# Criss-cross attention with whitening: the store of v behind the next tile's first high part, and the column split in twelve pieces

### What is the reference?

```python
q = jnp.einsum('nchw,oc->nohw', x, wq) + bq[None, :, None, None]   # x: (8, 512, 96, 96) f32, q and k: 64 channels
k = jnp.einsum('nchw,oc->nohw', x, wk) + bk[None, :, None, None]
v = jnp.einsum('nchw,oc->nohw', x, wv) + bv[None, :, None, None]
e_row = jnp.einsum('ncyx,ncyi->niyx', q, k)
e_col = jnp.einsum('ncyx,ncix->niyx', q, k)        # diagonal set to -1e30
attn = jax.nn.softmax(jnp.concatenate([e_row, e_col], axis=1), axis=1)
out = einsum('niyx,ncyi->ncyx', a_row, v) + einsum('niyx,ncix->ncyx', a_col, v)
x = gamma * out + x
# then whitening: mean, covariance of each group of 16 channels over all images,
# Cholesky factor, inverse, and dec = Linv @ (x - mean)
```

### What does the change do?

On ScalarE, in each tile t the wait for VectorE and the store of v of tile t-1 are moved behind the first high part of tile t+1. The six pieces of the second split, 16 columns each, become twelve of eight columns: of the two pieces in a tile, ScalarE does the first ahead of that high part, and the second where the whole piece stood; VectorE does both rests one after the other, where it did the one. The counts of the semaphores follow. The keys are moved by DMA in six pieces as before.

```diff
-                def qk_part(i, o=0):
-                    if o == 1:
-                        act.wait_ge(lines_ready, n * LINES + (2 * i + 2))
-                    nc.scalar.activation(qk_piece(qk_hi, i), raw_piece(o, i), ACT.Identity, scale=qk_up).then_inc(qk_high, 1)
+                def qk_part(i):
+                    nc.scalar.activation(row_piece(qk_hi, i), row_piece(qk_raw, i), ACT.Identity, scale=qk_up).then_inc(qk_high, 1)
+
+                def qk_col_part(g):
+                    act.wait_ge(lines_ready, n * LINES + (g + 1))
+                    nc.scalar.activation(col_piece(qk_hi, g), raw_cols[:, g * R:(g + 1) * R, :],
+                                         ACT.Identity, scale=qk_up).then_inc(qk_high, 1)
...
                     c = t - C_SPLIT
                     if late is not None:
                         exponentials(late + 1)
+                    if 0 <= c < QP:
+                        qk_col_part(2 * c)
+                    if t + 1 < NT:
+                        high_part(t + 1, 0)
                     store_v(t - 1)
...
                     if t - E_FIRST < 2:
                         qk_part(t - E_FIRST + 4)
-                    if t + 1 < NT:
-                        high_part(t + 1, 0)
                     if e is not None:
                         exponentials(e)
...
                     if 0 <= c < QP:
-                        qk_part(c, 1)
+                        qk_col_part(2 * c + 1)
                     if 0 < c <= QP:
                         move_low(c - 1, 1)
...
+                def qk_col_rest(g):
+                    dve.wait_ge(qk_high, n * (QP + NG) + (QP + g + 1))
+                    nc.vector.scalar_tensor_tensor(col_piece(qk_lo, g), raw_cols[:, g * R:(g + 1) * R, :], qk_up,
+                                                   col_piece(qk_hi, g), ALU.mult, ALU.subtract).then_inc(qk_low, 1)
...
                     if 0 <= t - C_SPLIT < QP:
-                        qk_rest(t - C_SPLIT, 1)
+                        qk_col_rest(2 * (t - C_SPLIT))
+                        qk_col_rest(2 * (t - C_SPLIT) + 1)
```

More of the change, by code:

```diff
@@ L150, in criss_cross_whitening_kernel, with row_piece, col_piece @@
         raw_cols = qk_raw.rearrange("p (y x) -> p x y", x=W)
[L152 to L157, removed]
+        def row_piece(part, i):
+            return part[:, i * PX:(i + 1) * PX]
+        def col_piece(part, i):
+            return part[:, i * R * H:(i + 1) * R * H].rearrange("p (l j) -> p l j", j=H)
         def qk_line(part, l):
@@ L526, in move_high @@
                 def move_high(i, o=0):
-                    act.wait_ge(qk_high, n * (2 * QP) + (o * QP + i + 1))
+                    act.wait_ge(qk_high, n * (QP + NG) + (QP + 2 * i + 2 if o else i + 1))
                     move(i, qk_hi, k_hi)
                 def move_low(i, o=0):
-                    act.wait_ge(qk_low, n * (2 * QP) + (o * QP + i + 1))
+                    act.wait_ge(qk_low, n * (QP + NG) + (QP + 2 * i + 2 if o else i + 1))
                     move(i, qk_lo, k_lo)
@@ L705, in line_sum, with qk_rest @@
                                             AX.X, ALU.add).then_inc(sums_done, 1)
[L707 to L710, removed]
+                def qk_rest(i):
+                    dve.wait_ge(qk_high, n * (QP + NG) + (i + 1))
+                    nc.vector.scalar_tensor_tensor(row_piece(qk_lo, i), row_piece(qk_raw, i), qk_up,
+                                                   row_piece(qk_hi, i), ALU.mult, ALU.subtract).then_inc(qk_low, 1)
+                def qk_col_rest(g):
+                    dve.wait_ge(qk_high, n * (QP + NG) + (QP + g + 1))
+                    nc.vector.scalar_tensor_tensor(col_piece(qk_lo, g), raw_cols[:, g * R:(g + 1) * R, :], qk_up,
+                                                   col_piece(qk_hi, g), ALU.mult, ALU.subtract).then_inc(qk_low, 1)
                 def turned_low(i):
@@ L924, in energies @@
                     if e % SUB == 0:
-                        pe.wait_ge(qk_low, n * (2 * QP) + (e // SUB + 1))
+                        pe.wait_ge(qk_low, n * (QP + NG) + (QP + g + 2 if o else e // SUB + 1))
                         pe.wait_ge(keys_moved[g // SUB], n * 64 + (o * 32 + 32))
```

### Where does the old version spend its time?

The page is one execution under the profiler, slowest core; times in us unless marked ns, Lnnn a source line. Parts: engine busy times, 40 slices in busy tenths (PEclk is TensorE's granted clock), DMA queues, the critical chain, the costliest instruction groups (busy, mean ns, idle before and its releaser), DMA issues.

```text
span 5445.3 us, 97912 instructions
## 1 busy us (share of the span) xinstructions
PE 4735.9 (87%) x41538; PEld 3741.1 (69%) x41538; DVE 3159.6 (58%) x3927; ACT 2209.5 (41%) x2895; POOL 1362.2 (25%) x1067
## 2 busy tenths in 40 slices
PE   8987999789988998799989998899889997687776
PEld 5777777776778677777777677867777777543333
DVE  6645774567556754577457755675557645533333
ACT  3543355235523453335523552345333542233332
POOL 1640056003710263005500471026301550000000
PEclk9998999899998999799989998899989998799999
DMA  6579857995799668985799569966897579699999
GB/s 224 183 211 290 277 154 224 277 301 166 219 241 289 214 201 210 277 274 154 220 279 305 154 216 245 288 215 206 221 291 259 168 217 282 211 403 428 427 428 406
DMA packets 862336, 1395.92 MB, mean 256 GB/s; under 512 B 42544, under 2 KB 731216, under 8 KB 830160
## 3 DMA queue, kind: packets, MB, share of 16 engines
q1 hardware_dynamic: 647536, 898.83, 57.7%
q10 hardware_dynamic: 214368, 490.83, 24.2%
HBM read 898.21 MB, written 453.55 MB: 248 GB/s over the span
## 4 chain that ended last, share of the span: by engine, by line
PE 49%; DMA 29%; POOL 7%; ACT 6%; DVE 5%; SPq 2%; issue 2%; ACTq 0%; DVEq 0%
PE pair L919 17%; DMA att<-y_dram 10%; PE bank L950 9%; PE pair L993 8%; DMA vbuf<-v_dram 8%; DMA xs<-v_dram 7%; POOL xs L414 4%; PE misc L1013 3%; POOL pbuf L428 3%; ACT qk L521 3%; DVE qk L709 2%; DMA xt<-v_dram 2%; PE bank L1003 2%; ACT xs L475 2%; PE bank L942 2%
## 5 line engine op out<-in xcount | busy, mean ns | idle before, releaser
L919 PE MATMUL pair<-wv_hi,xs 128*128 128x512 f32 x4608 | 1571.2, 406 | 99.4 <-POOL xs L414 93.8
L414 POOL TENSOR_TENSOR xs<-xt,xs 128x512 fp32r<-128x512 f32 x576 | 884.9, 1537 | 3064.1 <-ACT xs L475 3063.5
L811 DVE SCALAR_TENSOR_TENSOR qk<-pair,cst,qk 128x768 f32<-128x768 f32 x768 | 781.4, 1018 | 729.3 <-PE pair L993 727.7
L919 PEld LDWEIGHTS pair<-wv_hi,xs 128*128 128x128 f32 x4608 | 880.0, 191 | 322.7 <-POOL xs L414 91.2
L919 PE MATMUL pair<-wv_lo,xs 128*128 128x512 f32 x2304 | 914.3, 397 | 0.0
L679 DVE SCALAR_TENSOR_TENSOR vbuf<-pair,cst,vbuf 128x512 f16<-128x512 f32 x576 | 405.4, 745 | 600.1 <-ACT vbuf L482 600.1
L475 ACT CAST xs<-xt 128x512 fp32r<-128x512 f32 x576 | 378.8, 659 | 782.1 <-PE pair L919 611.0
L609 ACT ACTIVATE ytr<-bank,cst 128x512 f16<-128x512 f32 x384 | 262.6, 686 | 1007.6 <-PE bank L1003 512.8
L993 PE MATMUL pair<-att,vbuf 96*128 96x96 f16 x6144 | 350.1, 222 | 179.2 <-DMA vbuf<-v_dram 178.1
L880 DVE TENSOR_SCALAR att<-pair,cst 128x384 f32<-128x384 f32 x384 | 237.3, 618 | 459.7 <-PE pair L1041 459.7
L950 PE MATMUL bank<-att,wqk 128*128 128x384 f32 x1536 | 500.4, 487 | 0.0
(11 more groups left out here) (138 smaller groups left out, 6439.6 us busy)
## 6 DMA issues: line engine op xcount, KB each, us to landing
att<-x SPq DMA_DIRECT2D x192, 768.0 KB, 6.3
xt<-x SPq DMA_DIRECT2D x288, 512.0 KB, 4.2
v_dram<-vbuf ACTq DMA_DIRECT2D x288, 512.0 KB, 5.2
qk<-x SPq DMA_DIRECT2D x192, 768.0 KB, 10.7
y_dram<-qk ACTq DMA_DIRECT2D x192, 768.0 KB, 8.4
out<-att ACTq DMA_DIRECT2D x128, 1152.0 KB, 18.7
att<-y_dram SPq DMA_DIRECT2D x120, 1152.0 KB, 18.1
xt<-v_dram SPq DMA_DIRECT2D x256, 384.0 KB, 9.2
```

What stands on the lines that cost most here:

```text
L414: pool.tensor_tensor(xs[:, q, 1, :, :], xt[:, t % 2, :, q::SUB], xs[:, q, 0, :, :].bitcast(F32), ALU.subtract).then_inc(xs_lo, 1)
L811: nc.vector.scalar_tensor_tensor(dst, part, v_down, dst, ALU.mult, ALU.add).then_inc(pair_free, 1)
L919: last = nc.tensor.matmul(pair[:, t % 2, q, :], lhs, rhs, start=i == 0, stop=i == len(terms) - 1)
```

### What were the times without the change?

| what | value |
|---|---|
| time, median of 3 | 5433.53 us |
| profiled execution: time, span | 5447.07 us, 5445.3 us |
| mean granted clock of TensorE | 0.94 |
| TensorE matmul busy | 4735.9 us (87%) |
| VectorE busy | 3159.6 us (58%) |
| ScalarE busy | 2209.5 us (41%) |
| GpSimd busy | 1362.2 us (25%) |
| split piece of q and k on ScalarE, L521, 96 of them, median | 2.30 us |
| its rest on VectorE, L709, 96 of them, median | 2.70 us |
| high part of v on ScalarE, L482, in the tiles looked at | 1.1 us |
| second high part of x in those tiles, L475 | 0.64 to 0.66 us |

### Did it help?

Run time went down by 0.9%.

The changed kernel took 5387.07 us, median of 4 runs (5382.94 to 5394.72), beside 5434.86 us (5433.3 to 5444.62, 4 runs) before. The ratio is 0.991, with a 95% interval of 0.9893 to 0.9927. That is 48 us less, where 66 us less were forecast; the time lies inside the range.

What follows compares the result with a forecast made beforehand. A loop over ScalarE and VectorE, not TensorE, was taken to bound the projection beside the second split. 8.4 and 0.5 make 8.9 us an image, times eight 71 us, less a few for the clock: 5367 us, range 5335 to 5405.

Steps and rivals of the forecast that it cites:

- the stretch is bound by a loop over ScalarE and VectorE, closed by the store's wait, and not by TensorE: Value projection beside the second split: TensorE works 5.84 us, idles 2.66 us; the loop gives a period of 8.50 us.
- GpSimd's low part held while VectorE runs the rest: Tiles of the second split: GpSimd's low part takes 3.45 us while VectorE runs its 2.93 us rest.
- the change cuts the loop twice: Second split: first high part no longer behind the store's wait; split pieces and rests half as long, about 1.5 us.
- The idle time left: Tiles without energies: VectorE still holds GpSimd up to 1.5 us at a time, counted as 0.5 us idle per tile.
- some 6.4 us a tile: Four tiles without energies: each falls from 8.5 to about 6.4 us, together 8.4 us an image.
- VectorE is heavier in tiles 6 and 7: First two tiles of the split, with row energies: heavier on VectorE, so only 0.5 us gained from both together.
- ScalarE's work in a tile: Tiles of the split: 3.16 + 0.66 + 0.64 + 1.1, some 5.6 us, under TensorE's 5.84 us.
- The clock: A stretch may run at a lower granted clock when TensorE no longer pauses: a few us taken off the gain.
- the store's move gives nothing elsewhere: Outside the second split: TensorE itself releases the high part, so moving the store gains nothing.

### Why was the prediction right in direction and range, and too large in size?

**The main cause.** The kernel became faster because the column split (the second splitting of q and k, in the steps called tiles 6 to 11: ScalarE makes a piece's high part, VectorE its rest, the low part) is done in pieces half as long, so that VectorE's rest of the first half runs beside ScalarE's second half. With the twelve pieces alone, both left where the whole piece had been and the store where it was, the kernel took 5394.12 us beside 5442.06 us before (ratio 0.9914, 0.9888 to 0.994), an outcome that can't be told from that of the full change (5387.07 beside 5434.86, 0.991, 0.9893 to 0.9927). In the four tiles 8 to 11, summed over the eight images, the stretch went from 296.5 to 259.3 us with the short pieces alone, and to 252.1 us with the full change. With the short pieces alone one tile went from 8.50 us, high part to high part, to 7.39 us: the first rest starts 1.42 us earlier, and the two take 0.31 us more than one whole.

**That the stretch is bound by a loop over ScalarE and VectorE, closed by the store's wait, and not by TensorE: right.** Before, high part, split piece, rest, low part of v and store add up to the 8.50 us of a tile, 0.56 + 3.20 + 2.85 + 1.43 + 0.46, without a gap and without GpSimd, and the second units of the tiles followed each other after 8.5 us also where TensorE ran one of them at the low clock. TensorE's idle time for GpSimd's low part was 93.8 us before and 49.6 us after, and 44.4 of the 53.6 us that the profiled executions differ by up to the end of the last image lie in tiles 8 to 11. The forecast had GpSimd's low part held while VectorE runs the rest, and that is right too: a low part took 3.45 us behind a whole rest, 2.14 us behind the end of a short one, and 1.31 us when free. Two short rests back to back held it for 3.00 us in one place, nearly like a whole one; in another it got in between them and took 1.97 us. The Trainium skill names this shared port pair on its page "SBUF — State Buffer", section "Who interferes with whom"; the traces agree with it.

**That the change cuts the loop twice, by the store's move and by the halving: wrong in size for the move.** The prediction named both and gave neither the smaller part. The store's move alone took the first high part out of the loop (7.9 us a tile in place of 8.5) and won 10.1 us in tiles 8 to 11 (5424.14 beside 5444.09 us, 0.9951), and on top of the short pieces with the first of them ahead of the store it won 0.6 us there (252.7 to 252.1 us). Putting the first half piece ahead of the store's wait won 6.6 us more than leaving both behind it (259.3 to 252.7): in the second image tiles 10 and 11 took 13.4 us in place of 16.1, but tiles 8 and 9 took 17.5 us in place of 16.1. With six whole pieces in the new order the stretch took 287.2 us and the kernel 5427.91 beside 5444.09 us (0.9963). What went wrong was to follow the first high part, on which the store's wait is written, and not the second: before the change every wait of TensorE in tiles 8 to 11 stood before the second unit of a tile, whose high part comes behind the whole split piece on ScalarE. Moving the first one up leaves the whole piece behind the store's wait.

**The idle time left, forecast at 0.5 us a tile, 2 us an image: mis-sized, and the main reason for the smaller gain.** Measured, the waits left in an image were 0.9, 1.2, 2.8 and 0.8 us, together 5.7 us, and the stretch fell by 5.6 us an image and not by 8.4. The forecast of some 6.4 us a tile holds for tiles 10 and 11 of the second image, which took 6.5 and 6.9 us (the latter with some 1.1 us of energies before tile 12), and fails for tiles 8 and 9, which took 8.0 and 10.2 us. The prediction noted that VectorE is heavier in tiles 6 and 7 but took off the gain of those two tiles alone. Those tiles are no longer than before (122.5 us before and after); the arrears are paid in tiles 8 and 9. When the four rests of tiles 6 and 7 were cut to one column in eight, the gaps of tiles 8 to 11 fell from 41.5 to 17.4 us over the eight images, the stretch to 221.7 us and the kernel to 5347.23 us (one run). A smaller term was short as well: ScalarE's work in a tile, forecast at some 5.6 us with pieces of half the length, is 5.85 us with the 1.72 us that a short piece takes, no longer under TensorE's 5.84 us.

**The clock, forecast as a loss of a few us: right in sign, for another reason.** The forecast was a lower clock where TensorE no longer pauses. The trace shows the low one of the two clock levels, 1.2 in place of 2.4 GHz, right behind pauses. In the changed kernel, for example, two matmuls took 0.62 us ahead of the wait of 2.75 us and 1.05 us behind it:

```profile
733.76 0.62 PE L929 MATMUL pair<-wv_hi,xs 128*128 128x512 f32 x2
...
738.95 1.05 PE L929 MATMUL pair<-wv_hi,xs 128*128 128x512 f32 x2
```

Before, 16 units of these tiles ran for a part at the low clock, each right behind a wait of 2.6 to 4.1 us. Where a further tile of the stretch followed, 14 times, they cost nothing, since the loop over ScalarE and VectorE set the pace and the slow unit only filled TensorE's idle time. The two at the end of tile 11 made their images 1.5 us longer. After, 8 units ran so, seven of them right behind the wait of 2.7 to 2.8 us, and the eighth as the next unit, and now they lengthen the stretch: the image without one took 30.0 us, the others 31.6 and 32.5 us. Worked out from these times, the low clock cost an estimated 3 us before and 12 us after, so that some 9 us of the gain were lost to it. That the units' own time fell from 217.6 to 201.5 us over the eight images can therefore not be counted as a part of the gain. With rests of one tensor input on VectorE, where the longest wait was 0.6 us, there was no slow unit at all.

**That the store's move gives nothing elsewhere: wrong by 6.6 us.** Tile 20 went from 6.44 to 5.58 us in the second image, since the first high part is no longer behind the wait for the factors, and tiles 18 to 22 from 239.4 to 232.8 us. The kernels with the first high part ahead of the store took 231.2 to 233.6 us there, those without 238.1 to 239.4. Against this tiles 23 to 35 went from 767.1 to 772.6 us; no experiment looked at why, and the other kernels lie between 768.2 and 772.1 us. That the forecast came as near as 20 us owes some luck to these 6.6 us, which it had put at nothing; it would lie in its range without them too.

**What stays open.** The aggregation differs by 5.4 us in the two traces, but kernels with the same code there took from 1969.6 to 1989.5 us, so this says nothing of the change. Why tiles 8 and 9 took 18.2 us with the new order and 16.1 us with the old one, both with short pieces, was not tested. What the traces show is that VectorE's two rests took 4.07 and 4.08 us in tiles 6 and 7 with the new order, held by GpSimd, and 3.13 and 3.04 us with the old one.

### What carries over to other kernels?

Where one engine makes a piece and the next one reworks it, and both sit in a loop with other work, halving the piece shortens the loop even if nothing is moved, by somewhat less than half of the second engine's time (here by 1.11 us, where the rest took 2.93 us); look for this before the order is changed. When a unit waits, follow the very instruction that it waits for back through its engine's queue, not its sister with the visible semaphore. Work that an engine can't finish in its heavy tiles shows as idle time in the light tiles behind them, so price a stretch together with what comes before it. And add the loop up from start to start before anything is made of the engine that a wait names: TensorE waited for GpSimd here, but GpSimd was not in the loop that set the pace, and neither was TensorE's clock until the loop had been shortened.

### What was not expected of the hardware?

A VectorE multiplication with one tensor input and a scalar (0.96 us for 128x768, f32 to f16) still held GpSimd up: a low part beside two of them took 2.26 us in place of 1.31, and the pair 2.81 us in place of twice 0.96. The same page of the Trainium skill says that such an instruction can enter a mode that takes the shared pair too; that these were in that mode is not shown here, but the lengthening is.

The granted clock fell within a stretch that is dense with matmuls. In tiles 8 to 11 of the second image its mean was 0.91 before, with waits of TensorE up to 4.0 us, 0.95 after, with waits up to 2.75 us, and 1.00 with the one-input rests, with waits up to 0.6 us. In the changed kernel the unit behind the wait of 2.7 to 2.8 us took 4.6 us in place of 3.0 in six of the eight images and 5.5 us in one, so there the wait cost more than itself. Before, where another loop set the pace, the slow units cost nothing but for the two at the end of the stretch. With the light rests in tiles 6 and 7 even a wait of 2.19 us had a slow unit behind it in five of the eight images.
